# Two graph attention layers on one core: finishing in small steps, other shares, x by partition, strips of 1024

## The chip, the cores and the metric

One core of a Trainium2 chip (trn2). The metric is the device time of one execution in microseconds. The kernel before was timed in three runs: median 2549.1 us, 2547.22 to 2552.07.

## The reference

```python
def layer0(A, X, Ws, a):                     # N = 8192, 128 features
    Wh = X @ Ws
    e = leaky_relu((Wh @ a[:d]) + (Wh @ a[d:]).T, 0.2)
    return softmax(where(A > 0, e, -9e15), axis=1) @ Wh
def layer1(x, adj, W, attn_src, attn_dst):   # 4 heads of 32
    h = (x @ W.T).reshape(n, 4, 32)
    e = leaky_relu(sum(h * attn_src)[:, None] + sum(h * attn_dst)[None], 0.2)
    alpha = softmax(where(adj == 0, -inf, e), axis=1)
    return einsum('ijh,jhd->ihd', alpha, h).reshape(n, -1)
x = layernorm(x + layer0(adj, x, L0_gnn_Ws, L0_gnn_a))
x = layernorm(x + layer1(x, adj, L1_gnn_W, L1_gnn_attn_src, L1_gnn_attn_dst))
```

x is 8192 x 128 in float32, adj 8192 x 8192 in int32.

## The kernel before, in words

The text calls the two layers layer 1 and layer 2. exp(leaky_relu(s + t)) is a product of a factor of the row and one of the column, with other factors where s + t is above zero ("above") than where it is below ("below"). So the attention sum is two matrix products of 0/1 masks with weighted values, and no exponential is taken per pair. The values are split into two float16 parts, and beside them stands a column of weights for the denominator: 129 columns wide in layer 1, 33 per head in layer 2.

Each layer first projects (`project`, lines 96 to 344), then attends. Layer 1 (`attend_first`, lines 347 to 709) has 8 passes over slabs of 1024 rows; layer 2 (`attend_heads`, lines 712 to 1100) has 4 sweeps (one head each) of 4 slabs of 2048 rows, so 16 passes. A pass has 16 blocks; a block takes 4 tiles of 128 columns of adj against the whole slab, 128 matmuls, into 8 PSUM banks that are summed over the pass.

A block of layer 1: SP loads 2 MB of adj (`load_adj`, L431; 3 buffers, asked for again once `find_next_edges` of three blocks earlier is done), ACT compares scores (L488, 4 tiles) and finds the edges of two tiles (L496), DVE finds the other two (L567), joins mask and edges (L575), makes the other branch's mask (L584), and packs the edges into bytes for layer 2 (L593), which SP stores (L437). PE runs 128 matmuls (L701).

A block of layer 2: SP loads 1 MB of edge bytes (`load_edges`, L831; 4 buffers, asked for once PE is through with the block four before). Of the 4 tiles ACT compares 2 or 3 (L888), DVE the rest (L959), by `ACT_TILES`. DVE keeps the edges (L968). In three of four blocks ("whole", by `WHOLE`) PE multiplies the edges with the below values (66 columns, L1091) and the mask with both kinds (132 columns, L1094), and the below values are weighted by difference; in the fourth ("lean") DVE makes the other mask by xor (L976) and PE runs two products of 66 columns (L1084, L1087).

At the end of a pass ACT takes half of each bank's sums out (L516, L908) and DVE the other half (L602, L986), in block 2 of ACT's and block 1 of DVE's order of the next pass, which may begin a bank only when it is empty. The finishing is DVE's, in the next pass too, each piece after a block's own work. In layer 1: the lone rows (`add_lone`, L609 to L615) after block 1, the residual (`add_residual`, L620) after block 2, the moments (`row_moments`, L627 to L632) after block 3, the normalisation (`normalise`, L638) after block 5. In layer 2: `finish` (L995 to L1003, and in the last sweep the moments, L1009 to L1014) after block 2, `normalise` (L1022, last sweep only) after block 4. POOL takes the inverse root in between (L680, L1058). DVE waits between dependent pieces by `link`.

SP issues all transfers in one order. Within a pass of layer 1, after each block's edge store and adj load: the score rows of the next pass (L441) in block 8, the store of the last pass's x (L456) in block 9, the load of this pass's residual (L452) in block 11. Layer 2: block 8 the rows (L836), block 10 the store (L858), block 12 the residual (L851). x, x1 and out are in rows of 512 bytes, and a slab's tiles stand 128 rows apart. In layer 2 the values of a sweep's quarter are split in the last pass of the sweep before (L941 and L949 on DVE, L894 and L899 on ACT), those of the first sweep in pass 0.

adj and the edge bytes are in blocks of 512 rows (`STRIP`), two for a slab of layer 1 and four for one of layer 2.

Of the kernel before, what the change touches and what calls it, by code (L numbers as in the profile page):

```python
# [13 lines left out]
STRIP = 512  # L14
# [25 lines left out]
ACT_TILES = (2, 2, 3, 3)  # L40
WHOLE = (True, True, True, False)
# [8 lines left out]
class Layer:  # L50


    def __init__(self, index, heads, sweeps, strips):
# [8 lines left out]
        self.kind_stride = aligned(PARTS * self.part_stride)  # L62
        self.kinds = 2
        self.name = f"l{index}_"

    def allocate(self, nc, ctx, tiles):
        sb = lambda s, shape, dt: ctx.enter_context(nc.sbuf_tensor(self.name + s, shape, dt))
        S, H, W = self.sweeps, self.sweep_heads, self.width
        self.values = sb("values", [P, S, tiles * H, self.kinds * self.kind_stride], FP16)
# [26 lines left out]
def project(nc, keep, L, x_dram, feat_t_dram, proj, proj_t, att, score_row_dram, n):  # L96
# [11 lines left out]
    with ExitStack() as ctx:  # L108
# [49 lines left out]
        def _(sp):  # L158
            def load_feat(g):
                sp.dma_start(feat[:, g % FEAT_SLOTS],  # L160
                             x_dram[g * gw:(g + 1) * gw, :].rearrange("(t p) d -> p t d", p=P)
                             ).then_inc(feat_in[g % FEAT_SLOTS], 16)
# [93 lines left out]
        def _(act):  # L256
# [21 lines left out]
            nc.scalar.activation(L.factors[:, :, :, :, 0], z_alpha[:, :, :, :], ACT.Exp)  # L278
            nc.scalar.activation(L.factors[:, :, :, :, 1], z_beta[:, :, :, :], ACT.Exp)

        @block.vector
        def _(dve):
# [55 lines left out]
            nc.vector.tensor_scalar(L.wgt[:, 0], z_e[:, :, :, :], up[:, :], None, ALU.mult)  # L338
            nc.vector.tensor_scalar(L.wgt[:, 1], z_t[:, :, :, :], up[:, :], None, ALU.mult)
# [7 lines left out]
def attend_first(nc, keep, L, adj, edge_bytes, x, x1, score_row_dram, n):  # L347
# [13 lines left out]
    with ExitStack() as ctx:  # L361
# [51 lines left out]
        def parts(q, part):  # L413

            return (L.values[:, 0, group(q), :]
# [6 lines left out]
        def _(sp):  # L422
# [23 lines left out]
            def row_tiles(dram, p):  # L446
                return dram[p * rows:(p + 1) * rows, :].rearrange("(t p) d -> p t d", p=P)
# [14 lines left out]
            for g in range(blocks):  # L462
# [75 lines left out]
        def _(dve):  # L538
# [68 lines left out]
            def add_lone(p):  # L607
                dve.wait_ge(bank_out, (p + 1) * IT)
                link(nc.vector.tensor_scalar(lone[:, :], total[:, :, d], 0.0, None, ALU.is_equal))  # L609
                for i in range(IT):  # L610
# [4 lines left out]
                link(nc.vector.reciprocal(inv[:, :], total[:, :, d]))  # L615

            def add_residual(p):
                dve.wait_ge(x_in, 16 * (p + 1))
                for i in range(IT):
# [5 lines left out]
            def row_moments(p):  # L625
                for i in range(IT):
                    last = nc.vector.bn_stats(stats[:, i, :], x_sb[:, i, :])  # L627
                link(last)
                for i in range(IT):
# [5 lines left out]
            def normalise(p):  # L635
                dve.wait_ge(rstd_ready, p + 1)
                for i in range(IT):
# [520 lines left out]
```

## Time and profile before

| what | value |
|---|---|
| median of 3 runs | 2549.1 us |
| the profiled execution's own time | 2549.37 us |
| its span, first to last instruction | 2547.6 us |
| mean granted TensorE clock | 0.972 |
| busy PE, DVE, ACT | 92%, 88%, 84% |
| layer 1's matmuls | from 51.7 to 1040.0 us |
| layer 2's matmuls | from 1111.4 to 2525.7 us |

The span is what the profile divides; the execution's own time has 1.8 us more around it. PE counts as busy from a matmul's start to its modelled end, and matmuls overlap, so the mean of one (221 ns) is not the time from one to the next. TensorE has two clock levels here, 2.4 GHz (1.0 in the profile) and 1.2 GHz (0.5); a figure between is a mean over a stretch.

### The profile page before, as it was taken

How to read it: one execution, taken by the hardware profiler on the slowest of the kernel's cores; microseconds unless marked ns; L12 is line 12 of the kernel's file. 1: busy time of each engine (PE TensorE's matmuls, PEld its weight loads, DVE VectorE, ACT ScalarE, POOL GpSimd, SP SyncE). 2: the span in 40 equal slices, each digit the busy share in tenths (PEclk: the TensorE clock that was granted, in tenths of full speed). 3: DMA queues.
4: the chain of work that ended last, by engine and by line, in shares of the span. 5: the costliest groups of instructions: out<-in, count | busy, mean ns of one | idle time of the engine just before them, and what ended most of it. 6: DMA issues, size and time to landing. Idle time of an engine off the chain costs nothing.

```text
span 2547.6 us, 104645 instructions
## 1 busy us (share of the span) xinstructions
PE 2346.0 (92%) x49481; PEld 2326.6 (91%) x49481; DVE 2237.8 (88%) x2243; ACT 2144.3 (84%) x1643; POOL 39.3 (2%) x25
## 2 busy tenths in 40 slices
PE   4999999999999999669999999999999999988986
PEld 4999999999999999569999999999999999988986
DVE  7998888888878888589999999999998999898996
ACT  6998887878877888279999989999998999888784
POOL 0000000000000000000000000000000000000000
PEclk7999999999999999889999999999999999999998
DMA  6999999999999999356765766676667656756653
GB/s 232 334 341 347 369 348 354 360 355 354 348 356 347 363 344 368 108 168 216 234 220 197 225 217 215 204 228 211 211 209 225 225 202 208 232 192 223 224 178 123
DMA packets 296301, 663.56 MB, mean 260 GB/s; under 512 B 59520, under 2 KB 93120, under 8 KB 261056
## 3 DMA queue, kind: packets, MB, share of 16 engines
q1 hardware_dynamic: 295872, 656.88, 73.3%
q8 instruction: 387, 6.34, 0.9%
q14 instruction: 42, 0.34, 0.0%
HBM read 578.03 MB, written 78.81 MB: 258 GB/s over the span
## 4 chain that ended last, share of the span: by engine, by line
PE 30%; ACT 11%; DVE 9%; issue 7%; DMA 0%; POOL 0%; POOLq 0%; DVEq 0%
PE l_bank L1094 16%; ACT l_mask L888 10%; PE l_bank L1091 9%; DVE l_mask L959 3%; DVE l_mask L968 3%; PE l_bank L1084 2%; PE l_bank L1087 2%; ACT l_values L899 0%; DVE l_stats L1009 0%; DVE l_sums L986 0%; ACT l_low L908 0%; DVE l_rest L949 0%; DVE l_sums L995 0%; DVE l_neg L976 0%; ACT l_values L894 0%
## 5 line engine op out<-in xcount | busy, mean ns | idle before, releaser
L888 ACT ACTIVATE l_mask<-l_s_rows,l_t_neg 128x2048 int8<-128x2048 f32 x640 | 1226.7, 1997 | 98.9 <-PE l_bank L1094 80.7
L1091 PE MATMUL l_bank<-l_values,l_edge 128*128 128x66 f16 x12288 | 1094.4, 193 | 56.7 <-DVE l_sums L986 26.0
L1091 PEld LDWEIGHTS l_bank<-l_values,l_edge 128*128 128x128 fp8e4 x12288 | 1079.6, 97 | 49.4 <-DVE l_mask L968 42.9
L1094 PE MATMUL l_bank<-l_values,l_mask 128*128 128x132 f16 x12288 | 1097.0, 221 | 5.1 <-issue 4.9
L1094 PEld LDWEIGHTS l_bank<-l_values,l_mask 128*128 128x128 fp8e4 x12288 | 1083.1, 97 | 17.7 <-issue 17.5
L701 PE MATMUL l_bank<-l_values,l_mask 128*128 128x129 f16 x8192 | 942.3, 221 | 61.7 <-DVE l_neg L584 44.9
L701 PE MATMUL l_bank<-l_values,l_neg 128*128 128x129 f16 x8192 | 941.9, 221 | 0.0
L701 PEld LDWEIGHTS l_bank<-l_values,l_mask 128*128 128x128 fp8e3 (+1 forms) x8192 | 636.5, 99 | 70.4 <-DVE l_neg L584 52.6
L968 DVE SCALAR_TENSOR_TENSOR l_mask<-l_mask,l_edge 128x2048 int32<-128x2048 int32 x256 | 586.2, 2290 | 91.1 <-ACT l_mask L888 64.3
L701 PEld LDWEIGHTS l_bank<-l_values,l_neg 128*128 128x128 fp8e3 (+1 forms) x8192 | 638.7, 99 | 0.0
L488 ACT ACTIVATE l_mask<-l_s_rows,l_t_neg 128x1024 int8<-128x1024 f32 x512 | 545.9, 1138 | 101.5 <-PE l_bank L701 101.1
L959 DVE TENSOR_SCALAR l_mask<-l_s_rows,l_t_neg 128x2048 int8<-128x2048 f32 x384 | 480.8, 1280 | 1.1 <-DMA l_s_rows<-score_rows 1.1
L496 ACT ACTIVATE l_edge<-l_adj_sb,l_half 128x2048 int8<-128x2048 int32 x128 | 255.3, 1995 | 50.1 <-DMA l_adj_sb<-adj 49.7
L593 DVE TENSOR_SCALAR l_next_edge<-l_adj_sb 128x4096 int8<-128x4096 int32 x128 | 292.6, 2286 | 0.0
L567 DVE TENSOR_SCALAR l_edge<-l_adj_sb 128x2048 int8<-128x2048 int32 x128 | 156.8, 1225 | 152.3 <-DMA l_adj_sb<-adj 152.2
L1084 PE MATMUL l_bank<-l_values,l_mask 128*128 128x66 f16 x4096 | 264.1, 195 | 18.5 <-DVE l_neg L976 18.4
L1084 PEld LDWEIGHTS l_bank<-l_values,l_mask 128*128 128x128 fp8e4 x4096 | 259.3, 98 | 19.8 <-issue 19.1
L1087 PE MATMUL l_bank<-l_values,l_neg 128*128 128x66 f16 x4096 | 264.1, 195 | 0.1
L1087 PEld LDWEIGHTS l_bank<-l_values,l_neg 128*128 128x128 fp8e4 x4096 | 257.8, 99 | 0.2 <-issue 0.2
L575 DVE SCALAR_TENSOR_TENSOR l_mask<-l_mask,l_edge 128x1024 int32<-128x1024 int32 x128 | 156.2, 1220 | 5.9 <-ACT l_edge L496 4.9
L584 DVE SCALAR_TENSOR_TENSOR l_neg<-l_edge,l_mask 128x1024 int32<-128x1024 int32 x128 | 155.9, 1218 | 0.0
L976 DVE TENSOR_TENSOR l_neg<-l_mask,l_edge 128x2048 int32<-128x2048 int32 x64 | 146.2, 2285 | 0.0
(82 smaller groups left out, 631.2 us busy)
## 6 DMA issues: line engine op xcount, KB each, us to landing
l_adj_sb<-adj SPq DMA_DIRECT2D x128, 2048.0 KB, 9.7
l_edge<-edge_bytes SPq DMA_DIRECT2D x256, 1024.0 KB, 5.3
edge_bytes<-l_next_edge SPq DMA_DIRECT2D x128, 512.0 KB, 4.2
l_s_rows<-score_rows SPq DMA_DIRECT2D x16, 1024.0 KB, 9.0
l_feat_t<-x_t SPq DMA_DIRECT2D x8, 512.0 KB, 6.6
l_s_rows<-score_rows SPq DMA_DIRECT2D x8, 512.0 KB, 10.2
l_x_sb<-x SPq DMA_DIRECT2D x8, 512.0 KB, 11.9
x<-l_x_sb SPq DMA_DIRECT2D x8, 512.0 KB, 11.8
```

The source lines that it names most:

```text
L488: nc.scalar.activation(tiles_of(mask[g % ABOVES], t, t + 1)[:, :, 0, :], row_of(p), ACT.Sign, bias=L.t_neg[:, 0, c * JB + t, 0:1], scale=-1.0)
L496: nc.scalar.activation(tiles_of(edge[g % EDGE_MASKS], 0, ACT_EDGE_TILES), tiles_of(adj_sb[g % ADJS], 0, ACT_EDGE_TILES), ACT.Sign, bias=ha ...
L567: nc.vector.tensor_scalar(tiles_of(edge[g % EDGE_MASKS], ACT_EDGE_TILES, JB), tiles_of(adj_sb[g % ADJS], ACT_EDGE_TILES, JB), 0.0, BIT, AL ...
L593: nc.vector.tensor_scalar(next_edge[g % STORES][:, :], adj_sb[g % ADJS][:, :], 0.0, -ON, ALU.not_equal, ALU.mult).then_inc(next_edge_ready, 1)
L701: last = nc.tensor.matmul(bank_sums(i, branch), m[:, at:at + P].bitcast(kind), L.values[:, 0, j, column:column + W], start=begin and branc ...
L888: last = nc.scalar.activation(tile_of(mask[g % MASKS], t), row_of(p), ACT.Sign, bias=bias_of(g, t), scale=-1.0)
L959: last = nc.vector.tensor_scalar(tile_of(mask[g % MASKS], t), row_of(p), bias_of(g, t), ON, ALU.is_gt, ALU.mult)
L968: nc.vector.scalar_tensor_tensor(words, words, ON_WORDS, edge[g % EDGES][:, :].bitcast(I32), ALU.bitwise_and, ALU.bitwise_and).then_inc(po ...
L1084: nc.tensor.matmul(banks[b][:, above_at:below_at], lhs(pos), above, start=begin and within == 0, stop=end, skip_group_check=True)
L1087: last = nc.tensor.matmul(banks[b][:, below_at:below_at + C], lhs(neg), below, start=False, stop=end, skip_group_check=True)
L1091: nc.tensor.matmul(banks[b][:, below_at:below_at + C], lhs(edges), below, start=begin and within == 0, stop=False, skip_group_check=True)
L1094: last = nc.tensor.matmul(banks[b][:, above_at:below_at + C] .rearrange("p (k c) -> p k c", k=2), lhs(pos), both, start=False, stop=end, s ...
```

## The change

It touches both layers:

- `STRIP` is 1024: adj lies in HBM in blocks of 1024 rows, so a block's adj is one run of 16 KB a partition instead of two of 8 KB, and a block's edge bytes are stored in one run of 4 KB instead of two of 2 KB. Layer 2 loads a block's edge bytes by two DMAs, each from runs of 4 KB into four runs of 1 KB, so that a tile's 2048 rows are contiguous in SBUF.
- x, x1 and out are laid out by partition, [128, 64, 128]; a slab's load or store is one run a partition (4 KB in layer 1, 8 KB in layer 2's last sweep; the pieces of 128 bytes of the other sweeps remain).
- The finishing goes one step a block. Layer 1: blocks 2 to 7, 9 and 10, half a piece each. Layer 2: scale, join, divide, residual in blocks 2 to 5, in the last sweep moments in blocks 6 to 9, a quarter each, and normalisation in 11 to 14.
- SP's order: in layer 1 the store goes from block 9 to 13, the residual from block 11 to block 1 of the next pass. In layer 2 the store goes from block 10 to 14 (a pass of the last sweep: to block 0 of the pass after), the residual from block 12 to block 2 of the next pass. The last residual of each layer is loaded after the loop.
- Shares by kind of pass. Lean blocks: 5 of 16 in a steady pass, 3 in one that splits values and in the last sweep's (all 4 of 16 before; 64 in all in both). Tiles of ACT: 41 a pass, 42 in the last sweep's (40 before).
- In layer 2 the below values stand first and both kinds are contiguous, 132 columns in a row of 136, instead of two runs of 66 in rows of 144.

```diff
-STRIP = 512
+STRIP = 1024
-ACT_TILES = (2, 2, 3, 3)
-WHOLE = (True, True, True, False)
+LEAN_BLOCKS = {STEADY: (1, 4, 7, 10, 13), SPLITTING: (3, 8, 13), CLOSING: (3, 8, 13)}
+THIRD_ON_ACT = {STEADY: (1, 3, 5, 7, 9, 11, 12, 13, 15), SPLITTING: (0, 2, 4, 6, 8, 10, 12, 14, 15),
+                CLOSING: (1, 3, 5, 6, 8, 10, 11, 12, 13, 15)}
...
+    def kind_of(p):
+        s, k = passes[p]
+        if s == S - 1:
+            return CLOSING
+        return SPLITTING if p == 0 or k == slabs - 1 else STEADY
...
-        self.kind_stride = aligned(PARTS * self.part_stride)
+        self.kind_stride = PARTS * self.part_stride
+        self.row_stride = aligned(2 * self.kind_stride)
+        self.above, self.below = (0, 1) if heads == 1 else (1, 0)
...
             def row_tiles(dram, p):
-                return dram[p * rows:(p + 1) * rows, :].rearrange("(t p) d -> p t d", p=P)
+                return dram[:, p * IT:(p + 1) * IT, :]
...
-                if c == nb // 2 + 1 and p:
+                if c == nb - 3 and p:
                     store(p - 1)
-                if c == nb // 2 + 3 and p:
-                    load_residual(p)
+                if c == 1 and p > 1:
+                    load_residual(p - 1)
+            load_residual(passes - 1)
             store(passes - 1)
...
+            def finish_step(p, c):
+                half = IT // 2
+                if c in (2, 3):
+                    add_lone(p, (c - 2) * half, (c - 1) * half)
+                elif c in (4, 5):
+                    add_residual(p, (c - 4) * half, (c - 3) * half)
+                elif c in (6, 7):
+                    row_moments(p, (c - 6) * half, (c - 5) * half)
+                elif c in (9, 10):
+                    normalise(p, (c - 9) * half, (c - 8) * half)
...
-                sp.dma_start(edge[g % EDGES][:, :].rearrange("p (k n) -> p k n", k=strips),
-                             src[k, c, :, :, :]).then_inc(edge_in[g % EDGES], 16)
+                to = edge[g % EDGES][:, :].rearrange("p (t k r) -> p k t r", t=JB, r=STRIP)
+                for strip in range(strips):
+                    sp.dma_start(to[:, strip], src[k, c, strip]).then_inc(edge_in[g % EDGES], 16)
...
-                if c == nb // 2 + 2 and p:
+                if c == nb - 2 and p and kind_of(p - 1) != CLOSING:
                     store(p - 1)
-                if c == nb // 2 + 4 and p:
-                    load_residual(p)
+                if c == 0 and p > 1 and kind_of(p - 2) == CLOSING:
+                    store(p - 2)
+                if c == 2 and p > 1:
+                    load_residual(p - 1)
+            store(len(passes) - 2)
+            load_residual(len(passes) - 1)
             store(len(passes) - 1)
...
+            def finish_step(p, c):
+                if c == 2:
+                    scale(p)
+                elif c == 3:
+                    join(p)
+                elif c == 4:
+                    divide(p)
+                elif c == 5:
+                    add_residual(p)
+                elif passes[p][0] == S - 1 and c in (6, 7, 8, 9):
+                    row_moments(p, (c - 6) * IT // 4, (c - 5) * IT // 4)
+                elif passes[p][0] == S - 1 and c in (11, 12, 13, 14):
+                    normalise(p, (c - 11) * IT // 4, (c - 10) * IT // 4)
...
-                            last = nc.tensor.matmul(banks[b][:, above_at:below_at + C]
-                                                    .rearrange("p (k c) -> p k c", k=2), lhs(pos),
+                            last = nc.tensor.matmul(banks[b][:, below_at:above_at + C], lhs(pos),
                                                     both, start=False, stop=end,
```

## Rows read from the trace of the kernel before

**Rows 1.** The page: busy time of the engines, and one DMA queue.

```profile
PE 2346.0 (92%) x49481; PEld 2326.6 (91%) x49481; DVE 2237.8 (88%) x2243; ACT 2144.3 (84%) x1643; POOL 39.3 (2%) x25
...
q8 instruction: 387, 6.34, 0.9%
```

**Rows 2.** Windows cut at passes: us, busy time (instructions) of each engine, PEclk, DMA.

```profile
51.70:180.60 128.90, 119.97 (x2048) 117.73 (x2049) 122.68 (x86) 128.03 (x106) 0.00 (x0) 0.99 0.90 331
...
180.60:922.00 741.40, 710.65 (x12289) 704.58 (x12290) 612.86 (x691) 607.47 (x530) 15.31 (x6) 0.99 0.95 354
922.00:1040.00 118.00, 117.84 (x2048) 117.66 (x2048) 97.24 (x116) 88.00 (x77) 2.55 (x1) 0.99 0.84 315
...
1111.40:1202.70 91.30, 87.12 (x2049) 86.91 (x2050) 84.67 (x57) 89.21 (x57) 0.00 (x0) 0.95 0.64 215
1202.70:1372.60 169.90, 166.10 (x4096) 165.71 (x4097) 158.88 (x118) 157.10 (x100) 0.00 (x0) 1.00 0.68 221
1372.60:1460.90 88.30, 84.89 (x2048) 84.54 (x2049) 87.01 (x69) 84.62 (x56) 0.00 (x0) 0.98 0.67 212
1460.90:1719.80 258.90, 251.44 (x6144) 250.41 (x6145) 237.81 (x175) 234.47 (x146) 0.00 (x0) 0.99 0.66 215
...
1808.10:2066.20 258.10, 249.91 (x6144) 248.83 (x6145) 237.80 (x175) 234.37 (x146) 0.00 (x0) 1.00 0.66 216
...
2154.50:2241.70 87.20, 83.71 (x2048) 83.09 (x2049) 78.79 (x59) 76.93 (x47) 0.00 (x0) 1.00 0.66 221
2241.70:2525.70 284.00, 256.55 (x6144) 254.53 (x6144) 254.63 (x317) 224.34 (x141) 14.69 (x3) 0.97 0.59 199
```

**Rows 3.** Windows cut at blocks: layer 2's pass 1, then layer 1's pass 3.

```profile
1202.70:1219.50 16.80, 16.80 (x385) 16.80 (x386) 16.66 (x20) 15.43 (x10) 0.00 (x0) 1.00 0.55 186
1219.50:1223.38 3.88, 3.88 (x133) 3.88 (x130) 3.88 (x3) 3.69 (x2) 0.00 (x0) 1.00 0.64 208
...
427.00:436.00 9.00, 9.00 (x131) 9.00 (x132) 8.96 (x19) 5.08 (x5) 0.00 (x0) 0.81 0.89 343
...
435.90:479.40 43.50, 43.50 (x771) 43.50 (x769) 41.16 (x61) 36.96 (x30) 2.55 (x1) 1.00 0.92 345
508.40:550.10 41.70, 37.23 (x644) 36.35 (x642) 31.27 (x25) 34.16 (x35) 0.00 (x0) 1.00 0.96 365
```

**Rows 4.** Timeline of DVE in layer 1's pass 3: start, us, instructions.

```profile
434.35 2.20 DVE L611 SCALAR_TENSOR_TENSOR l_total<-l_all_sum,l_lone,l_total 128x129 f32<-128x129 f32 x8
```

**Rows 5.** Waits of layer 1's passes 1 to 6: us in total, times, longest.

```profile
DVE l_edge L567 <- DMA l_adj_sb<-adj: 127.0, 74, 3.8
...
PE l_bank L701 <- DVE l_total L602: 16.5, 7, 2.8
```

**Rows 6.** Timeline of DVE in layer 2's pass 14, block 2 (the finishing's first and last).

```profile
2343.20 1.25 DVE L995 TENSOR_TENSOR l_sums<-l_sums,l_factors 128x1056 f32<-128x1056 f32 x1
2344.49 0.71 DVE L996 TENSOR_TENSOR l_sums<-l_sums 128x528 f32<-128x528 f32 x1
...
2351.51 2.29 DVE L968 SCALAR_TENSOR_TENSOR l_mask<-l_mask,l_edge 128x2048 int32<-128x2048 int32 x1
```

**Rows 7.** Waits of layer 2's passes 13 to 15.

```profile
PE l_bank L1084 <- DVE l_neg L976: 15.6, 3, 5.3
```

**Rows 8.** Waits of layer 2's passes 4 to 6.

```profile
PE l_bank L1091 <- DVE l_sums L986: 5.8, 3, 3.2
```

**Rows 9.** Timeline of ACT, then of DVE, around the boundary of passes 4 and 5.

```profile
1548.08 15.28 ACT L888 ACTIVATE l_mask<-l_s_rows,l_t_neg 128x2048 int8<-128x2048 f32 x8
...
1535.26 2.48 DVE L959 TENSOR_SCALAR l_mask<-l_s_rows,l_t_neg 128x2048 int8<-128x2048 f32 x2
1537.65 2.28 DVE L976 TENSOR_TENSOR l_neg<-l_mask,l_edge 128x2048 int32<-128x2048 int32 x1
...
1546.87 0.90 DVE L986 TENSOR_TENSOR l_sums<-l_bank,l_low 128x132 f32<-128x132 f32 x4
```

**Rows 10.** Window of the end: the last store, 1 MB.

```profile
2535.00:2548.00 13.00, 0.00 (x0) 0.00 (x0) 4.19 (x16) 0.00 (x0) 2.87 (x1) 0.50 0.28 81
```

More of the change, by code:

```diff
@@ L68, in allocate @@
         S, H, W = self.sweeps, self.sweep_heads, self.width
-        self.values = sb("values", [P, S, tiles * H, self.kinds * self.kind_stride], FP16)
+        self.values = sb("values", [P, S, tiles * H, self.row_stride], FP16)
         self.t_neg = sb("t_neg", [P, S, tiles, H], FP32)
@@ L614, in add_lone, with add_residual @@
                 link(last)
[L615 to L619, printed above, removed]
+                if end == IT:
+                    link(nc.vector.reciprocal(inv[:, :], total[:, :, d]))
+            def add_residual(p, begin, end):
+                if begin == 0:
+                    dve.wait_ge(x_in, 16 * (p + 1))
+                for i in range(begin, end):
                     last = nc.vector.scalar_tensor_tensor(x_sb[:, i, :], total[:, i, 0:d],
@@ L726, in attend_heads @@
     per_bank = IT // BANKS
-    lean = [g for g in range(blocks) if not WHOLE[g % len(WHOLE)]]
+    def kind_of(p):
[3 more added lines that the diff above has]
+        return SPLITTING if p == 0 or k == slabs - 1 else STEADY
+    lean = [g for g in range(blocks) if g % nb in LEAN_BLOCKS[kind_of(g // nb)]]
     lean_before = lambda g: sum(b < g for b in lean)
@@ L928, in _ @@
             steps = [0]
+            total = sums[:, :, L.above, :]
             def link(instruction):
@@ L1043, in _ @@
                     take_out(p - 1, BANKS // 2)
-                if p and c == 2:
-                    finish(p - 1)
-                if p and c == 4:
-                    normalise(p - 1)
+                if p:
+                    finish_step(p - 1, c)
             take_out(len(passes) - 1)
-            finish(len(passes) - 1)
-            normalise(len(passes) - 1)
+            for c in range(nb):
+                finish_step(len(passes) - 1, c)
         @block.gpsimd
@@ L1074, in _ @@
                         pe.wait_ge(bank_out, (p - 1) * BANKS + b + 1)
-                    above_at, below_at = within * 2 * C, within * 2 * C + C
+                    below_at, above_at = within * 2 * C, within * 2 * C + C
                     for t in range(JB):
                         j = c * JB + t
-                        at_col = ((i // (STRIP // P)) * JB + t) * STRIP + i % (STRIP // P) * P
+                        at_col = t * rows + i * P
                         begin, end = j == 0, j == tiles - 1
-                        both = L.values[:, s, j, :].rearrange("p (k c) -> p k c", k=2)[:, :, 0:C]
-                        above, below = both[:, 0, :], both[:, 1, :]
+                        both = L.values[:, s, j, 0:2 * C]
+                        below, above = both[:, 0:C], both[:, C:2 * C]
                         lhs = lambda m: m[:, at_col:at_col + P].bitcast(FP8)
                         if g in lean:
-                            nc.tensor.matmul(banks[b][:, above_at:below_at], lhs(pos),
-                                             above, start=begin and within == 0, stop=end,
+                            nc.tensor.matmul(banks[b][:, above_at:above_at + C], lhs(pos), above,
+                                             start=begin and within == 0, stop=end,
                                              skip_group_check=True)
@@ L1154 @@
             for k, v in arrays.items()]
-    out = nc.dram_tensor("out", [n, P], FP32, kind="ExternalOutput").ap()
+    out = nc.dram_tensor("out", [P, tiles, P], FP32, kind="ExternalOutput").ap()
     build(nc, *args, out)
-    return run_bass_kernel_spmd(nc, [arrays], core_ids=[0]).results[0]["out"]
+    rows = run_bass_kernel_spmd(nc, [arrays], core_ids=[0]).results[0]["out"]
+    return np.asarray(rows).transpose(1, 0, 2).reshape(n, P)
```

123 lines of the change are left out of this document (65 added, 58 removed).

## The prediction, made blind

> **What bounds the kernel now.** I read the page first: PE is busy 92% of the span, DVE 88% and ACT 84% [rows 1], so no engine has far to go and an average cannot say what an edit is worth. So I cut the trace at the first matmul of each pass (2048 matmuls are a pass of 16 blocks in both layers) and read time, busy time and transfers pass by pass [rows 2]. The price of a block without a wait comes from stretches where PE never stops [rows 3]: six blocks of layer 1 take 43.5 us, 7.25 each; three whole blocks of layer 2 take 16.8, 5.60 each; a lean one takes 3.88.
>
> Layer 1: passes 1 to 6 take 741.4 us, 123.6 each [rows 2]; 16 blocks at 7.25 are 116.0. In pass 3 the 7.1 us above that sit in two places [rows 3]: the last five blocks before the boundary take 41.7 us instead of 36.25, and the first block after the boundary before takes 8.9 instead of 7.25 (131 matmuls in 9.0), while the granted clock of that stretch is 0.81, part of it at the lower of the two levels (1.2 GHz). The reader should see the order. DVE gets its finishing work in blocks 1 to 5 in lumps of some 2.2 us (five of them, the first stands in [rows 4]), which go on top of a block's own work. DVE frees the adj buffers late there, so DMA rests (its share is 0.92 from 435.9 to 479.4 [rows 3]). Then SP queues the score rows in block 8, the x store in block 9 and the x load in block 11, and DVE waits for adj, 127.0 us in six passes [rows 5]. At the boundary this lateness makes DVE late with emptying the banks, PE stops (16.5 us in 7 waits, up to 2.8 [rows 5]), and the slow clock follows. Pass 0 is another case: ACT is busy 128.03 of 128.9 us, on the splits of the values [rows 2].
>
> Layer 2 has three kinds of pass. Eight steady ones (1, 2, 4 to 6, 8 to 10) take 169.9 + 258.9 + 258.1 = 686.9 us, 85.9 each, against a floor of 12 x 5.60 + 4 x 3.88 = 82.7. The three splitting ones (3, 7, 11) take 88.3 each with DVE busy 87.0: DVE is the bound. Passes 13 to 15 take 284.0, 94.7 each, though DVE is busy only 84.9 and ACT 74.8 of that [rows 2]: there one lump of finishing, from 2343.20 to 2351.51, 8.3 us in block 2 [rows 6], is longer than DVE's lead, and PE stops up to 5.3 us before the lean block that follows [rows 7].
>
> **The change part by part.**
>
> Layer 1, spreading. The DVE instructions stay the same in number; three more links a pass cost 0.03 us each (from L995's end, 2344.45, to the next start [rows 6]): nothing. Each of blocks 2 to 7, 9 and 10 gets 0.8 to 1.6 us (half of a lump [rows 4], with what belongs to it) on top of DVE's own 5.7 (612.86/6 less some 11.5 of finishing, by 16 [rows 2]), so at most 7.3 beside PE's 7.25, covered by DVE's lead. Block 1 keeps the take-out alone.
>
> Layer 1, transfers. A pass moves 16 x (2.10 + 0.52) + 0.52 + 2 x 0.52 = 43.5 MB. They now need 0.95 x 123.6 = 117.4 us of DMA [rows 2], more than PE's 116.0. One MB in 512-byte pieces occupies DMA for 0.28 x 13 = 3.6 us [rows 10]; the x traffic in pieces of 4 KB at the mean rate (354/0.95 = 373 GB/s) takes 2.8, so 0.8 less. The edge store goes from 2 KB to 4 KB pieces: 8.4 MB at layer 2's rate for 2 KB pieces (215/0.66 = 326 GB/s [rows 2]) against 373 is 25.7 to 22.5, 3.2 less. The adj load goes from 8 KB to 16 KB pieces. The trace has no data piece of 16 KB; I take no change, as the nearest rows are the adj loads themselves; the far end is the instruction queue (rival 3). DMA's need becomes 113.4, under PE's 116.0.
>
> SP's order: the store goes from block 9 to 13, the load from block 11 to block 1 of the next pass. SP keeps step with DVE here, y is ready in block 10, and the store has four blocks to land before the load asks for it, so SP waits for neither; behind each stand one edge store and one adj load, pushed back by 1.3 us. That is one burst where three lay within four blocks, and what DVE gains on PE in a block without a step, 7.25 - 5.7 = 1.6 us, makes good one. PE's stops then shrink to the boundary, and with them the slow clock. Between the floor 116.0 and today's 123.6 I take 118.5: near the floor, because both causes are removed, with 2.5 left because the moved store lies just ahead of the boundary. Passes 1 to 6 save 6 x 5.1 = 30.6, and pass 7 its slow first block, 1.6. Pass 0 stays on ACT. **Layer 1: -32.2** (bounds 0 and -47).
>
> Layer 2, shares. A steady pass gets a fifth lean block and a 41st tile for ACT. PE: 11 x 5.60 + 5 x 3.88 = 81.0. ACT: 234.47/3 + 1.9 (15.28/8 [rows 9]) = 80.1. DVE: 237.81/3 - 1.2 (2.48/2) + 2.2 (L976, 2.28 with its overlap [rows 9]) = 80.3. Today's boundary stop is 5.8 us in passes 4 to 6 [rows 8]: DVE empties the first bank only after block 1's tiles and its L968, at 1546.87 [rows 9], when PE has run through its short lean block 15. After the change block 15 is whole (1.7 us longer), no longer asks DVE for its xor, and block 1 asks DVE for one tile instead of two: 2.2 + 1.2 us earlier, so this stop goes. Late next are the upper banks, behind block 1's new xor: counted by pass 4's steps they come within 1 us of PE. Three engines within 1 us of each other lose more to one another than one alone; pass 1 shows 1.5 above the floor, the splitting passes 1.3 above DVE's busy time. I take 2.0: 83.0 (bounds 81.0 and 86). **Eight steady passes: 686.9 to 664, -22.9.**
>
> Splitting passes: DVE loses a tile and a lean block, 87.0 - 3.4 = 83.6; PE rises to 13 x 5.60 + 3 x 3.88 = 84.4; ACT to 84.6 + 1.9 = 86.5 plus the waits it has now. The bound passes from DVE to ACT: **0** (bounds -4 and +6 in three). Pass 0 has ACT busy 89.2 of 91.3 and gets a tile more: **+1.5**.
>
> Closing passes: PE 84.4; DVE 84.9 - 2.4 - 2.2 = 80.3; ACT 74.8 + 3.8 = 78.6. The lump of 8.3 us becomes eight steps of 0.7 to 1.9, all within DVE's lead. Pass 12, which has no such lump, stands 4.5 above today's floor; I take 88.0, 3.6 above the new one. **284.0 to 264, -20**; pass 12 itself 87.2 to 86, **-1.2** (bounds -33 and -10 together).
>
> Edits that cost nothing. The edge load becomes two DMAs with 1 KB pieces in SBUF: 1 MB takes DMA between 3.2 us (2 KB, at 326 GB/s) and 3.6 (512 bytes [rows 10]), in blocks of 5.2; it is asked for three blocks ahead. With that cover gone DVE would wait some 0.5 us a block. The values with the below kind first: the 132 columns were read in two runs at 5.60/64 - 30.3 = 57.2 ns and layer 1's 129 in one run at 7.25/128 = 56.6; a break is worth at most 0.6 ns, so between -7 us and +2.5 in all; the 3 columns more explain it, so 0. SP: the store of a closing pass waits at the next pass but one's block 0 for a y that is due about one block later at most; behind it stands an edge load with as much slack. At the end, store 14 and load 15 run one after the other, some 10 us, begun two blocks (11 us) before the last matmul, with take-out and scaling (some 4 us) still to come: hidden, else up to +5. The x1 store at the layers' border and the last store move in larger pieces: **-0.5 and -0.9**.
>
> Sum: -32.2 - 22.9 + 0 + 1.5 - 20 - 1.2 - 1.4 = -76.2. The profiled execution took 2549.4 (span 2547.6), the median is 2549.1: no correction. **2473 us**, own range 2460 to 2486.
>
> **The rivals.**
>
> 1. Layer 1 is held by what memory gives, not by when it is asked. For: in the late blocks of pass 3 DMA's share is 0.96 at 365 GB/s [rows 3], and the mean of six passes is 354 [rows 2]. At 359.5, midway, 43.5 MB take 121.0: passes 1 to 6 save 15.6 and the total is 2488. Against: the share was 0.92 while DVE was behind. The Trainium skill, page DMA: Bandwidth & Descriptors, section Where 436 GB/s comes from, puts the limit for transfers with HBM at about 358 GB/s; by it a pass takes at least 121.5 us and larger pieces bring nothing. The trace reads 365 over 41.7 us, so it is no hard stop here, but near. Chance 0.17.
>
> 2. The three engines of layer 2 now tie and hand delays around; ACT, with 20 tiles more, becomes the bound: steady passes 85.0, splitting ones 89.8, +16 and +4.5: 2494. For: the 80.1, 80.3 and 81.0 above. Against: pass 1. Chance 0.16; with rival 1 together 2509, 0.06.
>
> 3. Slower: the 16 KB pieces of adj. The instruction queue's 387 packets of 16.4 KB took 0.9% of 16 x 2547.6 us, 948 ns each [rows 1]: 277 GB/s for 16 engines. At that rate adj alone takes 33.6 MB/277 = 121 us a pass, with the rest 148, and layer 1 loses 24 us a pass: some 2700. It decides from 329 GB/s down, where a pass takes 129 and layer 1 loses what layer 2 gains. Against: that queue writes elsewhere than adj does. Chance 0.06.
>
> 4. Every stage reaches its floor: layer 1 at 116.5, steady 81.8, closing 86: 2445, 0.08. The spreading changes nothing because the stops come from elsewhere and the shares cancel: 2549, 0.02.
>
> **How the numbers follow.** 0.45 for the forecast and its own range. The range 2440 to 2510 takes in rivals 1, 2, both together and the floors; only rival 3, no change and the edges of the sizes stay out. What a measurement of this kernel can tell from no change is about 0.2%, 5 us. Faster is all but rival 3 and no change: 0.92, same 0.02, slower 0.06.
>
> **What would show it.** Right: passes 1 to 6 of layer 1 near 118, the first block after a boundary at 7.25 with the clock at 1.00, DVE's waits for adj below 127 us; steady passes near 83, passes 13 to 15 near 88 with no stop of PE in block 3. Wrong: layer 1 still at 121 or more with DMA's share at 0.95 (rival 1), ACT busy all through layer 2 with PE waiting in every block (rival 2), DMA's rate below 329 in layer 1 (rival 3), or a new wait at the end of layer 2 for the last residual.

## The result, and the profile after

The changed kernel takes 2520.3 us (median of 4 runs, 2516.5 to 2525.8) against 2549.6 for the kernel before on the same chip (4 runs): 29.2 us faster, ratio 0.9884 with a 95% interval of 0.9867 to 0.9900. The direction was as forecast (76.2 us faster); the size was not, and the time lies above the range of 2440 to 2510. The profiled execution took 2525.75 us (span 2524.0), the highest of the four, so its stages account for 23.6 us of the difference; the other 5.6 are scatter between executions.

The first view is again the windows cut at passes, now of the kernel after (us, busy time and instructions of PE, PEld, DVE, ACT and POOL, PEclk, DMA's share, GB/s). In order: layer 1's passes 1 to 6, its pass 7; layer 2's pass 0, passes 1 and 2, pass 3, passes 4 to 6, passes 8 to 10, pass 12, passes 13 to 15. They answer to [rows 2].

```profile
180.00:914.40 734.40, 707.67 (x12288) 703.86 (x12288) 615.23 (x691) 607.38 (x529) 16.33 (x6) 0.99 0.93 357
914.40:1034.00 119.60, 117.92 (x2047) 117.47 (x2047) 97.72 (x116) 88.50 (x77) 2.64 (x1) 0.99 0.83 317
1106.30:1202.10 95.80, 90.23 (x2048) 89.98 (x2049) 81.68 (x56) 89.20 (x57) 0.00 (x0) 0.93 0.60 197
1202.10:1369.40 167.30, 164.83 (x4100) 164.53 (x4098) 161.61 (x118) 161.42 (x99) 0.00 (x0) 0.99 0.71 222
1369.40:1462.10 92.70, 86.56 (x2053) 86.30 (x2051) 82.27 (x64) 84.84 (x57) 0.00 (x0) 0.98 0.65 205
1462.10:1713.80 251.70, 247.00 (x6144) 246.13 (x6145) 241.60 (x177) 241.98 (x149) 0.00 (x0) 0.99 0.70 220
1806.40:2062.40 256.00, 247.96 (x6144) 246.33 (x6145) 241.83 (x178) 242.28 (x150) 0.00 (x0) 0.99 0.69 217
2155.10:2242.50 87.40, 85.77 (x2049) 85.15 (x2050) 76.32 (x59) 81.99 (x52) 0.00 (x0) 1.00 0.67 211
2242.50:2502.80 260.30, 256.79 (x6147) 255.27 (x6145) 239.33 (x306) 234.39 (x145) 14.69 (x3) 1.00 0.67 220
```

The three splitting passes end where the next window begins: 92.7, 92.6 and 92.7 us. Set against [rows 2], stage by stage:

| stage | before | after | change | predicted |
|---|---|---|---|---|
| layer 1, passes 1 to 6 | 741.4 | 734.4 | -7.0 | -30.6 |
| layer 1, pass 7 | 118.0 | 119.6 | +1.6 | -1.6 |
| layer 2, pass 0 | 91.3 | 95.8 | +4.5 | +1.5 |
| eight steady passes | 686.9 | 675.0 | -11.9 | -22.9 |
| three splitting passes | 264.9 | 278.0 | +13.1 | 0 |
| pass 12 | 87.2 | 87.4 | +0.2 | -1.2 |
| passes 13 to 15 | 284.0 | 260.3 | -23.7 | -20 |

Start, pass 0 of layer 1, the stretch between the layers and the end make up the remaining -0.4.

One row of this table is not typical. Four of the kernels tested below (e1, e4, g1 and g2) run the same layer 2 as the kernel after, and their eight steady passes take 667.2, 666.9, 665.4 and 666.0 us, not 675.0. These are g2's (passes 1 and 2, 4 to 6, 8 to 10):

```profile
1196.60:1361.50 164.90, 163.24 (x4102) 162.94 (x4099) 161.06 (x117) 161.23 (x99) 0.00 (x0) 1.00 0.71 225
1454.10:1703.90 249.80, 245.41 (x6144) 244.59 (x6145) 241.81 (x178) 241.70 (x149) 0.00 (x0) 1.00 0.72 223
1796.60:2047.90 251.30, 247.74 (x6144) 246.23 (x6145) 241.55 (x178) 242.18 (x149) 0.00 (x0) 0.99 0.70 221
```

About half of the difference lies in the first block after a splitting pass. This is pass 4's, in the kernel after and in e4:

```profile
1462.10:1471.70 9.60, 7.25 (x128) 7.12 (x129) 9.60 (x13) 8.06 (x7) 0.00 (x0) 0.82 0.25 85
```

```profile
1471.10:1479.20 8.10, 5.75 (x127) 5.62 (x128) 8.10 (x12) 8.06 (x7) 0.00 (x0) 1.00 0.43 131
```

PE stands still for some 2.35 us within the block in both, after a stop ahead of it of 2.45 and 1.2 us; only in the first does the granted clock fall, to 0.82, and the block's matmuls take 7.25 us instead of 5.75. In the profiled execution of the kernel after this happened in all three such blocks. In the splitting passes themselves, pass 0 and the closing passes, these kernels agree with the table (277.9 to 278.1, 95.4 to 96.3 and 260.2 to 262.3).

Inside the passes, windows cut at blocks (same columns): the last five blocks of layer 1's pass 3 and the first of its pass 4, then in layer 2's pass 3 three whole blocks, and block 7.

```profile
511.00:547.60 36.60, 32.56 (x570) 32.12 (x568) 27.74 (x21) 30.03 (x30) 0.00 (x0) 1.00 0.95 363
547.60:556.50 8.90, 8.88 (x128) 8.90 (x129) 8.46 (x13) 5.15 (x5) 0.00 (x0) 0.81 0.88 335
...
1369.40:1386.33 16.93, 16.93 (x388) 16.93 (x386) 14.79 (x16) 13.44 (x11) 0.00 (x0) 1.00 0.62 197
...
1409.70:1419.30 9.60, 5.88 (x123) 5.76 (x120) 9.58 (x6) 9.60 (x6) 0.00 (x0) 0.83 0.55 190
```

Layer 1 still stops PE in front of the boundary (32.56 us busy of 36.60), and still has a slow first block of 8.9 us with the granted clock at 0.81, part of it at 1.2 GHz, as in [rows 3]. In layer 2 a whole block takes 16.93/3 = 5.64 instead of 5.60 [rows 3], and block 7 of a splitting pass 9.60 with DVE and ACT busy all through it.

The waits of the kernel after: layer 1's passes 1 to 6, then layer 2's pass 3, then all of layer 2 (us in total, times, longest).

```profile
DVE l_edge L571 <- DMA l_adj_sb<-adj: 113.8, 81, 3.8
...
PE l_bank L716 <- DVE l_total L606: 17.8, 6, 4.0
...
ACT l_values L931 <- DVE l_rest L982: 7.9, 3, 3.5
DVE l_mask L1001 <- issue: 6.1, 3, 2.2
...
DVE l_mask L1001 <- DMA l_edge<-edge_bytes: 22.2, 24, 3.2
```

In layer 1 DVE's wait for adj fell from 127.0 only to 113.8, and PE's stop at the boundary did not shrink (16.5, now 17.8) [rows 5]. A row "<- issue" is a wait whose end the profile puts down to no other engine. The loads' price is on the page, from issue to landing in median us (the first line is of the kernel before, the second of the one after).

```profile
l_adj_sb<-adj SPq DMA_DIRECT2D x128, 2048.0 KB, 9.7
```

```profile
l_adj_sb<-adj SPq DMA_DIRECT2D x128, 2048.0 KB, 10.1
```

How the request is reached is in the timeline of pass 3: DVE of the kernel after, then SP's queue (start, us, instruction, in brackets the idle time before it), and then the same two steps in the kernel before.

```profile
473.33 1.23 DVE L571 TENSOR_SCALAR l_edge<-l_adj_sb 128x2048 int8<-128x2048 int32 x1 [0.75 <-DMA l_adj_sb<-adj]
474.48 1.22 DVE L588 SCALAR_TENSOR_TENSOR l_neg<-l_edge,l_mask 128x1024 int32<-128x1024 int32 x1
475.61 2.29 DVE L597 TENSOR_SCALAR l_next_edge<-l_adj_sb 128x4096 int8<-128x4096 int32 x1
...
477.93 0.33 SPq L440 DMA_DIRECT2D edge_bytes<-l_next_edge  x1
478.30 0.43 SPq L434 DMA_DIRECT2D l_adj_sb<-adj  x1
```

```profile
475.15 1.23 DVE L567 TENSOR_SCALAR l_edge<-l_adj_sb 128x2048 int8<-128x2048 int32 x1 [1.06 <-DMA l_adj_sb<-adj]
...
480.15 0.47 SPq L431 DMA_DIRECT2D l_adj_sb<-adj  x1
```

Here is a loop. The adj of block g+1 lands at 473.33; DVE finds its edges, then does the other branch and the packing of block g (L588, L597), and only after the packing may SP ask, at 478.30, for block g+3. That is 5.0 us, and the load takes 10.1: 15.1 us a round. With three buffers a round brings two blocks, 7.55 each, and PE needs 7.25. In the kernel before the same two steps are 475.15 (a start of L567) to 480.15 (SP's L431), 5.0, and 9.7: 14.7 us, 7.35 each.

One round and a median understate it. Taken as means over all loads of passes 1 to 6 in the trace, the kernel before needs 5.37 us from a landing to the request (6.4 to 6.8 in blocks 2 to 4, where the lumps stand) and 10.07 to land, the kernel after 5.07 and 10.22: 7.72 and 7.64 us a block, which are the 123.6 and 122.4 us a pass. The spreading took 0.30 us out of the reply, the loads landed 0.15 later, and half of the remaining 0.15, sixteen times, is the 1.2 us a pass that layer 1 gained. The trace of before already held its 7.72.

### The profile page after: what moved, and what is told of

Its sections match the earlier page's. It is cut to its first block, busy times and chain, and to the rows that moved or that the text cites. A ratio compares the mean times of both kernels' runs of the same rounds, so it can differ in the third digit from the quotient of the medians.

```text
span 2524.0 us, 104920 instructions
## 1 busy us (share of the span) xinstructions
PE 2345.0 (93%) x49481; PEld 2327.9 (92%) x49481; DVE 2215.1 (88%) x2223; ACT 2182.4 (86%) x1663; POOL 40.4 (2%) x25
## 4 chain that ended last, share of the span: by engine, by line
PE 36%; ACT 9%; issue 5%; DVE 4%; DMA 2%; POOL 0%; SPq 0%; POOLq 0%; DVEq 0%
PE l_bank L1149 19%; PE l_bank L1146 10%; ACT l_mask L920 8%; PE l_bank L1139 4%; PE l_bank L1142 4%; DVE l_mask L992 2%; DMA l_edge<-edge_bytes 2%; DVE l_mask L1001 1%; ACT l_values L931 1%; DVE l_rest L982 0%; DVE l_sums L1019 0%; ACT l_values L926 0%; DVE l_neg L1009 0%; DMA l_s_rows<-score_rows 0%; POOL l_rstd L1113 0%
## 5 line engine op out<-in xcount | busy, mean ns | idle before, releaser
L920 ACT ACTIVATE l_mask<-l_s_rows,l_t_neg 128x2048 int8<-128x2048 f32 x660 | 1261.1, 1990 | 30.8 <-PE l_bank L1149 28.1
L1001 DVE SCALAR_TENSOR_TENSOR l_mask<-l_mask,l_edge 128x2048 int32<-128x2048 int32 x256 | 586.2, 2290 | 99.6 <-ACT l_mask L920 39.8
L992 DVE TENSOR_SCALAR l_mask<-l_s_rows,l_t_neg 128x2048 int8<-128x2048 f32 x364 | 456.8, 1280 | 1.2 <-DMA l_s_rows<-score_rows 1.2
L597 DVE TENSOR_SCALAR l_next_edge<-l_adj_sb 128x4096 int8<-128x4096 int32 x128 | 292.6, 2286 | 0.0
L588 DVE SCALAR_TENSOR_TENSOR l_neg<-l_edge,l_mask 128x1024 int32<-128x1024 int32 x128 | 155.9, 1218 | 0.4 <-PE l_bank L716 0.4
## 6 DMA issues: line engine op xcount, KB each, us to landing
l_adj_sb<-adj SPq DMA_DIRECT2D x128, 2048.0 KB, 10.1
```

What stands on the lines that cost most here:

```text
L597: nc.vector.tensor_scalar(next_edge[g % STORES][:, :], adj_sb[g % ADJS][:, :], 0.0, -ON, ALU.not_equal, ALU.mult).then_inc(next_edge_ready, 1)
L920: last = nc.scalar.activation(tile_of(mask[g % MASKS], t), row_of(p), ACT.Sign, bias=bias_of(g, t), scale=-1.0)
L992: last = nc.vector.tensor_scalar(tile_of(mask[g % MASKS], t), row_of(p), bias_of(g, t), ON, ALU.is_gt, ALU.mult)
L1001: nc.vector.scalar_tensor_tensor(words, words, ON_WORDS, edge[g % EDGES][:, :].bitcast(I32), ALU.bitwise_and, ALU.bitwise_and).then_inc(po ...
```

## The experiments

Every time below is one kernel's on its chip, with that chip's kernel before beside it; "1 run" means a single execution. The four executions of the kernel after lie 9 us apart, so differences of single executions are read by stages where that is possible.

| kernel | us | before there | below it |
|---|---|---|---|
| after | 2520.3 (4 runs) | 2549.6 | 29.2 |
| e1_adj4 | 2476.6 (1 run) | 2543.8 | 67.2 |
| e2_lift5 | 2483.6 (1 run) | 2543.8 | 60.2 |
| e3_row144 | 2516.9 (1 run) | 2543.8 | 26.8 |
| e4_l1_lumps | 2529.9 (1 run) | 2543.8 | 13.9 |
| f1_adj4_lift5 | 2446.8 (4 runs) | 2553.5 | 106.7 |
| f2_two_runs | 2445.0 (4 runs) | 2553.5 | 108.5 |
| f3_before_adj4 | 2501.0 (1 run) | 2553.5 | 52.6 |
| f4_old_shares | 2522.8 (1 run) | 2553.5 | 30.8 |
| g1_pack_first | 2475.3 (1 run) | 2551.9 | 76.6 |
| g2_stores2 | 2514.3 (1 run) | 2551.9 | 37.6 |
| g3_edge_runs | 2436.0 (4 runs) | 2551.9 | 115.9 |

**A fourth adj buffer** (from the kernel after; one store buffer less makes room).

```
-ADJS = 3
+ADJS = 4
...
-STORES = 3
+STORES = 2
```

> The changed kernel with four adj buffers in layer 1 instead of three, and two buffers for the edge bytes to be stored instead of three (to make room). Theory A (layer 1 still waits because with three buffers only one load is queued behind the running one, so the load that lands last on one of the 16 engines holds the whole block: a load takes 7.67 us although DMA is busy 0.92 of the time): with one load more in the queue the other engines go on, passes 1 to 6 fall from 122.4 to about 117.5, DVE's waits for adj (113.8 us in six passes) to under 40, the whole by some 30 us to about 2490. Theory B (memory gives no more than about 355 GB/s, rival 1 of the prediction): the passes stay at 121 to 123 and the DMA rate at 354 to 358.

Layer 1's passes 1 to 6 in this kernel (window, columns as above):

```profile
179.20:875.50 696.30, 696.26 (x12288) 696.29 (x12289) 613.07 (x691) 603.09 (x530) 15.27 (x6) 1.00 0.97 378
```

That is 116.05 us a pass, the floor of 16 x 7.25, with PE busy throughout and the clock at 1.00, better than the 117.5 expected. DMA moves 378 GB/s, so 357 was not what memory could give: rival 1 is out. A load takes longer (11.1 us on the page), but a round now brings three blocks: (5.0 + 11.1)/3 = 5.4 us each, under PE's 7.25. (The 7.67 us of the expectation is no landing time; it is near the 7.65 from one load to the next.)

**Is it the buffer, or the late request?** From the kernel after, three buffers, DVE packs before it looks for the next edges.

```
 keep_edges(g)
+find_next_edges(g)
 if g + 1 < blocks:
     find_edges(g + 1)
 other_branch(g)
-find_next_edges(g)
```

> The changed kernel, three adj buffers, with DVE packing the edges for layer 2 right after it has joined mask and edges, before the next block's edges and the other branch, so that an adj buffer comes free some 2.3 us earlier in DVE's order. Theory A (layer 1 waits because a load is asked for too late, one load's time before it is needed): passes 1 to 6 fall from 122.4 to 117 to 120, if the other branch, now 2.2 us later in DVE's order, doesn't hold PE instead. Theory B (only a load more in the queue helps, so that the 16 engines need not wait for the slowest): they stay within 1 us.

Layer 1's passes 1 to 6, and two successive requests in SP's timeline:

```profile
180.10:876.80 696.70, 696.70 (x12293) 696.37 (x12290) 612.99 (x691) 603.05 (x529) 19.75 (x6) 1.00 0.97 377
```

```profile
473.43 0.43 SPq L434 DMA_DIRECT2D l_adj_sb<-adj  x1
...
480.67 0.43 SPq L434 DMA_DIRECT2D l_adj_sb<-adj  x1
```

Moving one line does what the buffer did: requests come every 7.24 us and the passes take 116.1, where 117 to 120 were expected. The packing of block g no longer waits behind the landing of block g+1, so a request hangs on a landing three blocks back, not two, and the loop was the cause, not the number of buffers as such. This also speaks against the reason that e1's expectation gave, a further load in the queue for the 16 engines: here there is none.

**Control: two store buffers, three adj buffers** (`STORES = 2` alone).

> The changed kernel with two buffers for the edges to be stored instead of three and still three for adj: the control to the run with four adj buffers. Both theories expect no change, 122 to 123 a pass in layer 1, since an edge store lands in 4.2 us and a block takes 7.25. If this alone gave the gain, passes would be at 116.

Passes 1 to 6 of layer 1:

```profile
180.40:909.20 728.80, 704.21 (x12288) 701.29 (x12288) 615.22 (x691) 607.04 (x530) 15.82 (x6) 0.99 0.94 360
```

121.5 us a pass against 122.4, which is scatter: the same layer 1 takes 729.5 us in e2, 734.9 in e3 and 733.3 in f4. Giving up a store buffer does not explain e1's 116.05.

**The kernel before with a fourth adj buffer** (the edit of e1 in the kernel before).

> The kernel before the change, with four adj buffers and two for the stored edges, nothing else. Theory A (the number of buffers alone decides layer 1, the lumps and the store in block 9 are then covered): passes 1 to 6 at 116 to 117 as with the change, the whole 40 to 45 us below the kernel before. Theory B (spreading and buffers are needed together): passes 1 to 6 above 118.

Passes 1 to 6 of layer 1:

```profile
179.20:877.40 698.20, 697.29 (x12289) 696.25 (x12288) 610.85 (x692) 603.06 (x530) 15.30 (x6) 1.00 0.97 377
```

116.4 us a pass with the finishing in lumps, SP's old order and the old layouts. Once the loop is open, DVE's lead covers the lumps. The whole is 52.6 us below its kernel before, where 40 to 45 were expected.

**The kernel after with layer 1's finishing and SP order of before.**

```
-if c == nb - 3 and p:
+if c == nb // 2 + 1 and p:
     store(p - 1)
...
-if c in (2, 3):
-    add_lone(p, (c - 2) * half, (c - 1) * half)
+if c == 1:
+    add_lone(p, 0, IT)
...
```

> The changed kernel with layer 1's finishing undone: the pieces whole after blocks 1, 2, 3 and 5, the x store in block 9 and the residual in block 11 as before; strips of 1024, x by partition and layer 2 stay changed. Theory A (loads of adj are the bound of layer 1, and the lumps cost nothing that was not lost anyway): passes 1 to 6 within 1 us of the changed kernel's 122.4, with the lost time again in blocks 10 to 15. Theory B (the spreading brought what layer 1 gained, 1.2 us a pass, and the transfers nothing): 123.6. Theory C (the spreading alone costs time at the boundary): below 121.

Passes 1 to 6 of layer 1:

```profile
181.60:924.40 742.80, 709.01 (x12292) 702.90 (x12290) 612.60 (x691) 607.90 (x529) 15.30 (x6) 0.99 0.93 354
```

123.8 us a pass, as before the change (123.6), though rows by partition and larger edge stores are still in. So in this layer the new layouts brought nothing, and spreading with SP's order 1.4 us a pass (122.4 against 123.8; 1.3 to 2.2 with the other kernels of the same layer 1).

**ACT's second split step one block later** (layer 2 of the kernel after). The step (L931) needs what DVE's L982 leaves.

```
-for s, q in splits_at(p, c, split_begin, 4):
+for s, q in splits_at(p, c, split_begin, 5):
     lift(s, q)
```

> The changed kernel with ACT's second split step (the lift) one block later in ACT's order in layer 2. Theory A (in a splitting pass ACT is now the bound, and it stands still three times, 7.9 us, at the lift for a DVE step that is queued behind DVE's own wait for ACT): those waits go, passes 3, 7 and 11 fall from 92.7 to 88 to 89, block 7 from 9.5 to under 6.5, and the first block after them from 9.6 to under 7; the whole by 12 to 20 us. Theory B (ACT's tiles alone are too many in these passes): they stay above 91.5.

Layer 2's pass 3, window and the longest of its waits:

```profile
1355.90:1442.10 86.20, 85.25 (x2053) 85.01 (x2051) 82.54 (x66) 84.91 (x58) 0.00 (x0) 1.00 0.69 215
```

```profile
DVE l_mask L1001 <- issue: 1.6, 1, 1.6
```

86.2 us instead of 92.7, with ACT's work the same (84.9) and its wait for L982 no longer among the leading ones; pass 0 falls from 95.8 to 89.0. The three splitting passes (259.7) and pass 0 together save 25 us. The first block after a splitting pass takes 7.4 to 7.7 us at a clock of 1.00, against 7.3 to 9.7 in the kernels with the split step of the change. The whole, one execution, is 31 us lower (60.2 against 29.2), more than the 12 to 20 expected; f1 below gives 27 for the same edit (2474.7 to 2447.4 in span, against e1).

**The shares of before in layer 2** (the rest of the change stays).

```
-lean = [g for g in range(blocks) if g % nb in LEAN_BLOCKS[kind_of(g // nb)]]
+lean = [g for g in range(blocks) if g % 4 == 3]
...
-    return 3 if g % nb in THIRD_ON_ACT[kind_of(g // nb)] else 2
+    return 3 if g % 4 in (2, 3) else 2
```

> The changed kernel with the shares of before in layer 2 (lean every fourth block, 2, 2, 3, 3 tiles on ACT); the spread finishing and the rest stay changed. Theory A (the shares gain in steady and closing passes and lose in splitting ones): steady passes up from 83.5 to about 85, splitting ones down from 92.7 to 88 to 89, passes 13 to 15 near 90 because DVE has a lean block and two tiles more. Theory B (the spreading alone made the closing passes faster): passes 13 to 15 stay at 86 to 88.

Pass 3, and passes 13 to 15:

```profile
1365.10:1452.80 87.70, 84.01 (x2053) 83.48 (x2051) 86.79 (x69) 85.25 (x58) 0.00 (x0) 1.00 0.68 213
...
2233.70:2499.90 266.20, 253.94 (x6143) 251.92 (x6139) 253.01 (x315) 224.79 (x141) 14.69 (x3) 0.99 0.65 216
```

Splitting passes are back near 88 (DVE the busiest), the eight steady ones take 688.2 in all, and pass 0 takes 91.3. Against the profiled execution of the kernel after, the new shares gain 13 us in the steady passes and 6 in the closing ones, and lose 15 and 4.5 in the splitting passes and pass 0: nothing on balance. Against the four other kernels with the same layer 2 they gain 21 to 23 in the steady passes and 4 to 6 in the closing ones, some 6 to 10 us on balance. The change without its new shares takes passes 13 to 15 from 284.0 [rows 2] to 266.2, 88.7 each, between what the two theories expected.

**The whole block's 0.04 us.** First the row of values was made 8 columns longer (144), in case its place in memory mattered.

```
-self.row_stride = aligned(2 * self.kind_stride)
+self.row_stride = aligned(2 * self.kind_stride) + (0 if heads == 1 else COLUMNS)
```

> The changed kernel with layer 2's value rows 144 columns apart, as before, instead of 136; the order of the kinds and the one run of 132 stay. Theory A (a whole block takes 5.64 us instead of 5.60 because of where the rows start): back to 5.60, 192 whole blocks give 8 us. Theory B (it is the one run, or the below kind's place): 5.64 stays and the time too.

Three whole blocks of pass 3:

```profile
1367.30:1384.20 16.90, 16.90 (x389) 16.90 (x386) 14.81 (x16) 13.41 (x12) 0.00 (x0) 1.00 0.65 199
```

No difference. Next, the two repairs together, to have a tight layer 2 to measure in (`ADJS = 4`, `STORES = 2`, splits from block 5):

> The changed kernel with both: four adj buffers (two for the stored edges) and the lift one block later. If the two losses are separate, in different layers, they add: layer 1's passes 116.1, the splitting passes 86.2, the whole near 2437 (2520 - 44 - 37, with some 3 us of spread between executions). If the lift's run was a lucky execution: 2450 or more.

It takes 2446.8 us, ratio 0.9578 (0.9562 to 0.9594). Layer 1 and the splitting passes came as expected (116.1, 86.2); the total is 10 us over. The expectation had added the totals of two single executions; by stages layer 1 gives 43 us (38 of them in passes 1 to 6) and the split step 27, which makes 2450, and on this chip the kernel before, too, was 4 us slower. On this kernel the two kinds were then laid in two runs of 66 columns again (rows of 144), the below kind still first.

```
-both = L.values[:, s, j, 0:2 * C]
+both = L.values[:, s, j, :].rearrange("p (k c) -> p k c", k=2)[:, :, 0:C]
...
```

> The run before it with layer 2's values in two runs of 66 in rows of 144 again, the below kind still first. Theory A (the one run of 132 costs the 0.6 ns by which a pair of matmuls in a whole block is slower): whole blocks back to 5.60, 192 of them give 7 us, the time near 2430. Theory B (the below kind first costs it, because the second product begins in the same PSUM columns as the first): 5.64 stays, the time within 2 us of the run before it.

Three whole blocks of its pass 3, and DVE's wait for edges in its layer 2:

```profile
1318.20:1335.00 16.80, 16.80 (x388) 16.80 (x386) 14.91 (x14) 16.80 (x13) 0.00 (x0) 1.00 0.67 205
```

```profile
DVE l_mask L1000 <- DMA l_edge<-edge_bytes: 7.8, 13, 1.4
```

The block is back at 5.60: one run of 132 costs 0.04/64 = 0.6 ns a matmul pair more than two runs of 66, and the order of the kinds has no part in it. But the time, 2445.0 us, ratio 0.9574 (0.9560 to 0.9589), is only 2 below f1, where 192 whole blocks should have given 7.7 and 2430 was expected; with four executions each that lie 5 us apart, a gain of this size is not shown in the time. In the profiled executions layer 2 is 4.5 us shorter (1362.7, now 1358.2), although in f2 the first blocks of passes 1 and 4 ran at a clock of 0.82 (9.5 and 9.3 us, in f1 7.7 and 7.4 at 1.00).

**Edges in one DMA with 4 KB runs in SBUF** (from f2).

```
-to = edge[g % EDGES][:, :].rearrange("p (t k r) -> p k t r", t=JB, r=STRIP)
-for strip in range(strips):
-    sp.dma_start(to[:, strip], src[k, c, strip])
+sp.dma_start(edge[g % EDGES][:, :].rearrange("p (k n) -> p k n", k=strips),
+             src[k, c, :, :, :])
...
```

The masks of layer 2 are laid out in strips to match.

> The fastest kernel so far (four adj buffers, the lift later, values in two runs) with layer 2's masks and edges in strips of 1024 per tile again, so that a block's edge bytes come by one DMA in runs of 4 KB in SBUF, and ACT and DVE write a tile in two runs. Theory A (the 1 KB pieces cost: DVE's waits for edge loads rose from 6.1 to 21.0 us with the change): those waits fall to under 8 us and the time by 3 to 10 us, to 2435 to 2442. Theory B (that wait is covered by DVE's lead): the waits fall and the time stays within 3 us of 2445.

All of layer 2 in f2, then in g3 (windows), and g3's wait for edges:

```profile
1062.70:2420.90 1358.20, 1336.58 (x32759) 1331.42 (x32760) 1287.40 (x1074) 1304.39 (x814) 14.70 (x3) 1.00 0.69 221
```

```profile
1063.90:2412.00 1348.10, 1333.69 (x32768) 1329.99 (x32766) 1287.37 (x1074) 1302.50 (x814) 14.70 (x3) 1.00 0.65 222
```

```profile
DVE l_mask L999 <- DMA l_edge<-edge_bytes: 3.2, 6, 1.2
```

Layer 2 falls by 10.1, the total to 2436.0 us, ratio 0.9549 (0.9532 to 0.9566), the fastest of all kernels here, 3.4% below the change itself when each is set against its own kernel before (0.9549/0.9884). Set so, the edit gives 7.4 us (115.9 against 108.5), 9.0 by the medians. That the 1 KB pieces alone cost this is not shown: the masks changed their layout with them, DVE's waits for edges account for 4.6 of the 10.1, and 2.5 lie in pass 1's first block, which kept its clock this time.

## Why the prediction was right and wrong

**Layer 1: -32.2 forecast, -5.4 measured; the largest miss.** The step that failed is "DMA's need becomes 113.4, under PE's 116.0" and the 118.5 drawn from it. The need itself came true: 0.93 x 122.4 = 113.8. It was not the pace. The prediction took the wait for adj to follow from DVE's lumps and SP's queue; it never added up landing, packing, request and landing, which is 7.72 us a block before and 7.64 after against PE's 7.25, all of the time a pass takes. DVE's lumps had a part in it, but only 0.30 us a round. e1 and g1 opened the loop in two ways and reached 116.1, with PE's stop at the boundary and the slow block gone; f3 reached 116.4 with the lumps left in; e4 puts what was credited with both causes at 1.4 us a pass. Rival 1 came nearer (121.0 a pass) for a reason that e1 excludes. The Trainium skill, page DMA: Bandwidth & Descriptors, section Where 436 GB/s comes from, gives about 358 GB/s as a core's limit for transfers with HBM, half of what a stack gives its two cores. The kernel after runs at 357, which looks like agreement, and e1 sustains 378 over 696 us on the one core in use: the measurement decides, and the agreement was chance.

**Splitting passes: 0 forecast, bounds -4 to +6, measured +13.1; pass 0: +1.5, measured +4.5.** "The bound passes from DVE to ACT" was right. The term "86.5 plus the waits it has now" failed twice. It was not added up: ACT's wait in pass 3 of the kernel before is 3.7 us,

```profile
ACT l_values L899 <- DVE l_rest L949: 3.7, 2, 3.4
```

so the term gives 90.2, 1.9 above the 88.3 of a splitting pass, and not 0. And the wait did not stay: it was taken over from a time when ACT had slack, and it doubled. After the change busy 84.84 and 7.9 waiting for DVE's L982 are 92.7, the pass. DVE itself idles 6.1 us ahead of L1001 in that pass. The profile names no releaser, but the timeline fits ACT:

```profile
1403.86 9.56 ACT L920 ACTIVATE l_mask<-l_s_rows,l_t_neg 128x2048 int8<-128x2048 f32 x5
...
1409.72 2.29 DVE L1001 SCALAR_TENSOR_TENSOR l_mask<-l_mask,l_edge 128x2048 int32<-128x2048 int32 x1 [2.25 <-issue]
```

Three tiles of 1.9 us, as many as ACT has of that block, end at 1409.6, and DVE goes on at 1409.72. So each engine seems to wait for work that stands behind the other's wait; that one block of delay removes it is shown (e2: 86.2). Rival 2 named this mechanism and priced it at 89.8.

**Steady passes: -22.9 forecast, -11.9 measured in the profiled execution, -19.7 to -21.5 in the four other kernels with the same layer 2.** The forecast term was nearly right. The boundary stop went as described: before, PE waits for DVE's L986 ahead of every pass's first matmul (5.8 us in passes 4 to 6 [rows 8]); after, that wait is left only where a pass follows a splitting one (4.8 of the 6.0 us of passes 4 to 6 belong to pass 4), and elsewhere up to 1.2 us are left ahead of the upper banks. What the prediction did not price is the splitting pass's lateness handed on to the next pass, whose first block takes 7.3 to 9.7 us; the profiled execution had the slow clock in all three such blocks.

**Closing passes: -20 forecast, -23.7 measured.** Right, as to the cause too: f4 shows some 18 of it without the new shares. Pass 12, forecast at -1.2, stayed where it was (+0.2).

**Edits put at nothing.** The values with the below kind first and both kinds in one run, put at 0 between -7 and +2.5, cost 0.04 us a block, some 7.7 us of PE's time, outside the bounds and against the sign that the prediction's comparison with 56.6 ns suggested. The edge load in 1 KB pieces was put at nothing and was not covered once PE was tight: the waits for edges rose from 6.2 to 22.2 us, and g3, which takes the pieces and the mask layout back together, got 7 to 9 back. The 16 KB pieces of adj (rival 3) cost nothing: 357 to 378 GB/s stand against the 329 at which it would have decided.

Of the 47 us between forecast and median, layer 1 makes 27 and the splitting passes with pass 0 another 16. What stays open: why one run of 132 is read more slowly, and why the slow clock follows some of the stops after a splitting pass and not others.

## What to carry to other kernels

A DMA share times a time is a need, not a pace: for each buffered load add up landing, last reader, request and landing, divide by the blocks that a round brings, and set that against the engine's block time. When work moves between engines, the receiver's present waits become path as soon as it is the bound, so add them to its busy time in the kind of pass where its slack is least, and ask which pass inherits its lateness. Before buying a buffer, look whether the instruction that frees it can be issued earlier: here one moved line gave as much. And before explaining a stage from one profile, read the same stage in every run that leaves it alone: the steady passes looked like a miss of 11 us until four other runs were read.

## What the runs showed of the hardware

One run of 132 columns in f16, read as a matmul's values, was slower than two runs of 66: 5.64 (after) and 5.63 (e3) against 5.60 us a whole block (before and f2). DMA sustained 378 GB/s at a share of 0.97 over 696 us on this core. In the windows read here the granted clock fell behind a stop of PE (0.81 in the 8.9 us after a layer 1 boundary, 0.82 in the 9.6 us after a splitting pass) and was 1.00 over all six passes of layer 1 once the stops were gone; not every stop was followed by a fall (1.00 in e4's 8.1 us, with PE still for as long within the block, though for less ahead of it).
